# All eight gain products on GpSimd behind gates, VectorE's sums and second norms in a PSUM bank, two matmuls of zeros per group

**Profiler page.** The page is one execution under the profiler, slowest core; times in us unless marked ns, Lnnn a source line. Parts: engine busy times, 40 slices in busy tenths (PEclk is TensorE's granted clock), DMA queues, the critical chain, the costliest instruction groups (busy, mean ns, idle before and its releaser), DMA issues.

```text
span 71.9 us, 1322 instructions
## 1 busy us (share of the span) xinstructions
PE 51.9 (72%) x465; PEld 38.4 (53%) x465; DVE 60.0 (83%) x125; ACT 44.6 (62%) x60; POOL 14.7 (20%) x20
## 2 busy tenths in 40 slices
PE   3996999999998999919227993976559367459000
PEld 1335999999995897717005631661518017337000
DVE  2059936999999998999999999999999999996700
ACT  0703242083079996884888699999999995503200
POOL 1000000400030004005131048406054484000000
PEclk9999999999999999999999569999999996555555
DMA  0999993065038001900565319999929999999851
GB/s 12 287 402 406 410 410 142 9 126 92 0 67 152 0 0 29 191 3 0 109 109 137 87 46 285 202 231 270 251 45 273 284 316 207 274 265 250 320 205 55
DMA packets 4619, 12.51 MB, mean 174 GB/s; under 512 B 512, under 2 KB 640, under 8 KB 4608
## 3 DMA queue, kind: packets, MB, share of 16 engines
q0 software_dynamic: 2016, 5.51, 38.1%
q1 hardware_dynamic: 2160, 5.90, 21.7%
q10 hardware_dynamic: 432, 0.97, 3.6%
HBM read 3.72 MB, written 3.15 MB: 96 GB/s over the span
## 4 chain that ended last, share of the span: by engine, by line
DVE 35%; PE 25%; ACT 14%; issue 12%; DMA 7%; DVEq 1%; SPq 1%; ACTq 0%
ACT hidden_rounded L394 11%; DMA pixels<-in_x 7%; PE ps_ffn L578 7%; DVE centred L711 6%; DVE hidden_act L777 6%; PE ps_stats L525 6%; PE ps_ffn L500 4%; DVE result L749 4%; PE ps_hidden L558 4%; DVE hidden_q L786 3%; DVE inv_std L725 2%; DVE square_sums L718 2%; DVE inv_std L754 2%; PE ps_hidden L525 2%; ACT packed_t L385 2%
## 5 line engine op out<-in xcount | busy, mean ns | idle before, releaser
L394 ACT ACTIVATE hidden_rounded<-ps_hidden 128x1024 f16<-128x1024 f32 x24 | 23.3, 1024 | 0.9 <-PE ps_hidden L558 0.8
L558 PE MATMUL ps_hidden<-packed_t,w1q 96*128 96x512 fp8e5 x48 | 14.1, 401 | 5.5 <-ACT hidden_rounded L394 4.5
L578 PE MATMUL ps_ffn<-w2q,hidden_q 128*128 128x96 fp8e5 x192 | 11.7, 228 | 5.2 <-DVE hidden_q L786 4.8
L319 POOL DMA_DIRECT2D result<-pixels x8 | 8.2, 1019 | 34.6 <-DVE result L749 34.4
L578 PEld LDWEIGHTS ps_ffn<-w2q,hidden_q 128*128 128x128 fp8e5 x192 | 10.4, 110 | 8.4 <-DVE hidden_q L786 6.0
L404 ACT ACTIVATE ffn_rounded<-ps_ffn 128x768 f16<-128x768 f32 (+1 forms) x9 | 8.4, 934 | 6.7 <-PE ps_ffn L578 6.7
L777 DVE TENSOR_SCALAR hidden_act<-hidden_rounded,b1q 128x1024 f16<-128x1024 f16 x24 | 11.3, 490 | 0.3 <-issue 0.3
L363 ACT ACTIVATE squares<-centred 128x768 f32<-128x768 f32 (+1 forms) x9 | 6.7, 766 | 7.2 <-DVE centred L711 7.2
L558 PEld LDWEIGHTS ps_hidden<-packed_t,w1q 96*128 96x128 fp8e5 x48 | 3.9, 102 | 10.5 <-ACT hidden_rounded L394 5.5
L786 DVE TENSOR_SCALAR hidden_q<-hidden_act 128x2048 uint16<-128x2048 uint16 (+1 forms) x16 | 8.9, 563 | 0.3
L525 PE MATMUL ps_stats<-squares,fixed 128*128 128x128 f32 x72 | 9.1, 278 | 0.2 <-DVE square_sums L718 0.2
(11 more groups left out here) (46 smaller groups left out, 41.8 us busy)
## 6 DMA issues: line engine op xcount, KB each, us to landing
pixels<-in_x SPq DMA_DIRECT2D x8, 384.0 KB, 6.5
result<-pixels POOLq DMA_DIRECT2D x8, 384.0 KB, 4.6
out<-result SPq DMA_DIRECT2D x7, 384.0 KB, 3.5
result<-ffn_out POOLq DMA_DIRECT2D x6, 384.0 KB, 4.5
fixed<-in_fixed ACTq DMA_DIRECT2D x1, 497.5 KB, 5.5
out<-result ACTq DMA_DIRECT2D x1, 384.0 KB, 3.2
fixed<-in_fixed ACTq DMA_DIRECT2D x1, 64.0 KB, 3.5
```

What stands on the lines that cost most here:

```text
L319: pool.dma_start(result[:, n], pixels[:, n], accum_op=ALU.add).then_inc(s.residual[n], 16)
L394: nc.scalar.activation(hidden_rounded[:, i % HIDDEN_BUFS], ps_hidden[:, i % 2], ACT.Copy).then_inc(s.hidden_rounded, 1)
L558: last = nc.tensor.matmul(ps_hidden[:, i % 2, b * BANK:(b + 1) * BANK], w1q[:, t * P:(t + 1) * P], packed_t[:, n % 2].bitcast(E5M2)[:, b:: ...
L578: last = nc.tensor.matmul(ps_ffn[:, half, at * CQ:(at + 1) * CQ], hidden_q[:, n % 2, t, col * P:(col + 1) * P].bitcast(E5M2)[:, 0::2], w2q ...
```

**Old kernel.**

- median of 3 executions: 73.88 us (73.87 to 75.79)
- the profiled execution: own time: 73.69 us
- the profiled execution: span, first to last instruction: 71.9 us
- mean granted TensorE clock: 0.892 of full
- DMA packets: 4619, 12.51 MB
- HBM read, written: 3.72 MB, 3.15 MB

**Task.**

```python
# x: (8, 24, 64, 64) f32; C = 24 channels, HIDDEN = 96
x = x + conv(ln_c(x))            # ln_c: normalised over the channels, eps 1e-6
t = tokens(x)                    # (8, 4096, 24)
t = t + ffn(ln_t(t), W1, b1, W2, b2)   # ln_t: over the channels, eps 1e-5
# conv(v) = v * V / (V + 1e-6); V counts, for each pixel, the walks that visit it.
#   The length of their steps depends on a Sobel map of v's mean over the channels. That mean
#   is zero up to rounding, and then V is a fixed pattern, so V / (V + 1e-6) is a constant "share".
# ffn: operands rounded to 5 exponent and 2 mantissa bits, sums to 5 and 10:
def qlinear(x, W, b):
    y = q_acc(einsum('bsk,nk->bsn', q_mul(x), q_mul(W)))
    return q_acc(y + q_mul(b))
h = relu(qlinear(x, W1, b1)); y = qlinear(h, W2, b2)
```

**Patch.**

1. Products. All eight are made on GpSimd (`conv` in its block), each ahead of its `add_pixels`, and each behind a gate, a wait on a semaphore of VectorE's work that the product doesn't need: `norm2` 1 and 2 for groups 0 and 1, `hidden_act` 3, `hidden_q` 2, `hidden_act` 6 and 7, `hidden_q` 7, `hidden_act` 13 for groups 2 to 7 (`hidden_act` counts the `bias_relu` calls, three a group; `hidden_q` the `quantise_hidden` calls, two a group). The adding DMAs stand in a new order between them.
2. `channel_sums` and `norm2` move from SBUF to a PSUM bank `ps_values`, which only VectorE touches. The squares of units 2 and 3 are summed in `ps_ffn` instead of `ps_stats`, which is gone, and so `second_layer(0)` also waits for the last `take_var`.
3. `keep_busy(n)`: two 128x512 matmuls of zeros for each of the groups 1 to 7.
4. The late sums are cut into four pieces of six matmuls, with other work between. Group 7's second layer goes to `ps_hidden` instead of `ps_ffn`. `inverse_std`, `second_inverse` and the halves of group 7 become calls of their own, and the orders of all engines are written anew.

```diff
--- before.py
+++ after.py
@@ -77,6 +77,10 @@
 
 HIDDEN_BUFS = 4
 WARM = 11
+FILL = 2
+
+CONV_ON_POOL = [0, 1, 2, 3, 4, 5, 6, 7]
+CONV_ON_VECTOR = [n for n in range(NG) if n not in CONV_ON_POOL]
 
 ADD_BY_DMA = range(0, 6)
 ADD_ON_VECTOR = range(6, NG)
@@ -112,7 +116,8 @@
         self.inv_std2 = sem(f"inv_std2_{i}")
         self.norm2 = sem(f"norm2_{i}")
...
         ps_turned = pb("ps_turned", [P, BANK], F32)
         ps_ffn = pb("ps_ffn", [P, 2, BANK], F32)
-        ps_stats = pb("ps_stats", [P, BANK], F32)
+        ps_values = pb("ps_values", [P, BANK], F32)
+        channel_sums, norm2 = ps_values[:, 0:NG * GPIX], ps_values[:, NG * GPIX:2 * NG * GPIX]
...
         ps_square = [partial_sums(ps_hidden[:, 0], 1), partial_sums(ps_hidden[:, 1], 1)]
-        ps_square += [partial_sums(ps_stats[:], count) for count in UNIT_SIZE[2:]]
-        ps_peak = ps_stats[0:1, 0:P]
+        ps_square += [partial_sums(ps_ffn[:, 1], count) for count in UNIT_SIZE[2:]]
+        ps_peak = ps_hidden[0:1, 1, 0:P]
 
...
+            def conv(s, n):
+
+                pool.wait_ge(s.gain, unit_of(n) + 1)
+                wait_centred(pool, n, len(channel_steps(n)) - 1)
+                nc.gpsimd.tensor_tensor(result[:, n], centred[:, n], group_values(gain, n), ALU.mult).then_inc(s.conv_pool, 1)
+
...
             def first_groups(s):
+                pool.wait_ge(s.norm2, 1)
+                conv(s, 0)
                 add_pixels(s, 0)
+                pool.wait_ge(s.norm2, 2)
+                conv(s, 1)
                 add_pixels(s, 1)
+                pool.wait_ge(s.hidden_act, 3)
+                conv(s, 2)
                 add_pixels(s, 2)
+                pool.wait_ge(s.hidden_q, 2)
+                conv(s, 3)
                 add_pixels(s, 3)
+                pool.wait_ge(s.hidden_act, 6)
+                conv(s, 4)
+                add_pixels(s, 4)
+                pool.wait_ge(s.hidden_act, 7)
+                conv(s, 5)
+                add_pixels(s, 5)
                 add_ffn_by_dma(s, 0)
-                add_pixels(s, 4)
                 add_ffn_by_dma(s, 1)
-                add_pixels(s, 5)
+                pool.wait_ge(s.hidden_q, 7)
+                conv(s, 6)
+                add_pixels(s, 6)
+                pool.wait_ge(s.hidden_act, 13)
+                conv(s, 7)
                 add_ffn_by_dma(s, 2)
+                add_pixels(s, 7)
                 add_ffn_by_dma(s, 3)
                 add_ffn_by_dma(s, 4)
-                add_pixels(s, 6)
                 add_ffn_by_dma(s, 5)
-                add_pixels(s, 7)
 
...
+            def sum_late_channels(part):
+
+                if part == 0:
+                    for n in range(4, NG):
+                        pe.wait_ge(pixels_in[n], 16)
+
+                    pe.wait_ge(sums_taken, 1)
+                for c in range(part * 6, (part + 1) * 6):
                     last = nc.tensor.matmul(ps_late_channels, ident, pixels[:, 4:NG, c, :],
                                             start=(c == 0), stop=(c == C - 1))
-                last.then_inc(sums_ready, 1)
+                if part == 3:
+                    last.then_inc(sums_ready, 1)
...
+            def keep_busy(s, n):
+
+                if n < NG - 1:
+                    pe.wait_ge(s.ffn_rounded, n)
+                else:
+                    pe.wait_ge(s.turned_copied, NG)
+                for i in range(FILL):
+                    nc.tensor.matmul(ps_ffn[:, i % 2] if n < NG - 1 else ps_turned[:], warm[:, 0:P], warm[:], start=True, stop=True)
...
                 sum_channels(2)
                 sum_squares(0)
+                sum_squares(1)
+                sum_late_channels(0)
                 sum_channels(3)
-                sum_squares(1)
-                sum_late_channels()
-                sum_squares(2)
+                sum_late_channels(1)
                 pe.wait_ge(ident_cast, 1)
                 turn(s, 0)
-                sum_squares(3)
+                sum_late_channels(2)
                 pe.wait_ge(first_weights, 1)
                 pe.wait_ge(var_taken, 1)
                 first_layer(s, 0, 0)
+                sum_late_channels(3)
+                sum_squares(2)
                 pe.wait_ge(var_taken, 2)
                 first_layer(s, 0, 1)
+                sum_squares(3)
+                turn(s, 1)
+                first_layer(s, 0, 2)
                 sum_squares(4)
-                first_layer(s, 0, 2)
...
+                keep_busy(s, 6)
                 second_layer(s, 6)
+                keep_busy(s, 7)
                 find_peak()
-                second_layer(s, 7)
+                second_layer(s, 7, 0)
+                second_layer(s, 7, 1)
...
```

286 lines of the change are left out of this document (154 added, 132 removed).

**Effect.** Run time went down by 3.5%.

The changed kernel takes **71.42 us** (median of 5, 71.06 to 72.74) against 73.87 us of the kernel before on the same chip (median of 5), a ratio of 0.965 with a 95% interval of 0.959 to 0.970. The forecast was 71.8 us, range 70.2 to 74.4. Some executions of either kernel are a few per cent longer than the rest; ratios and intervals leave them out, and the profiled one of the changed kernel is one of them: it took 72.41 us with a span of 70.5, where the others have spans of 69.3 to 69.6.

The account below looks back on a forecast made before the run. VectorE bounds the kernel, DMA engines close behind. VectorE's end: 68.3 + 0.6 - 0.9 - 5.2 + 2.9 - 1.1 = 64.6; SP's last store lands at 69.4 against 71.5, -2.1, giving a median of 71.8 us, range 70.2 to 74.4.

Parts of the forecast that it names:

- The late sums' copy at 19.8: Start of the kernel: VectorE's copy of the late sums, waiting for PE, comes at 19.8 us, 0.6 later than before.
- Products 0 and 1 bring nothing, quantise(1) -0.87, six products -5.2: VectorE around the late sums' copy: first two products save nothing, quantise(1) done earlier saves 0.87 us, six later products 5.2.
- PSUM operands at 0: VectorE's centring and quantising with an operand in PSUM cost 0 us extra; upper end 0.5 us in all.
- T = 1.6: Time of one product on GpSimd: 1.6 us, a tenth above the slowest 768-element reduction; upper bound 4.8.
- The stop, +2.9: VectorE stands still under GpSimd products wherever its work behind the gate gives no cover: 2.9 us in all.
- Rival 2: No stop: GpSimd products hold VectorE only 0.8 us in all, VectorE ends at 62.5, median 70.8 us; chance 0.17.
- The waits of the end, -1.1: Group 7's end: VectorE's two waits, 0.62 and 0.47 us, go as PE may keep its clock and output uses freed banks.
- VectorE's end at 64.6: VectorE's last instruction ends at 64.6 us instead of 68.3, 3.7 earlier, by the sum of its terms.
- The stores: Kernel's end: SP's stores of groups 5 and 6 wait for POOL's last adding DMA; last landing 69.4 us, 2.1 earlier.
- a sign of being wrong: End of the kernel: the prediction listed ACT's store landing last among the signs that would show it wrong.
- Rival 3, the end eaten: End of the kernel: DMAs or a fallen clock eat the gain, no change, 72.5 to 74.8 us, middle 73.3; chance 0.25.
- Rival 4: Slower through long GpSimd products: each further us adds five stops, 76.8 us at 2.6 us a product; chance 0.16.

**Why the prediction was right, step by step.**

- **The late sums' copy at 19.8, later than before.** Direction and cause right: 20.19, with 1.41 us of waiting for PE's L552. It is 0.4 later than the sum: PE starts on the last pixels at 12.51 where I had 12.2, and takes 0.1 more for its pieces. I also held this copy to be the gate of what follows. The kernel with the late sums in one piece shows that it isn't alone: there the copy comes 1.1 earlier, and the time is 1.2 longer.
- **Products 0 and 1 bring nothing, quantise(1) -0.87, six products -5.2.** Right as counted: from the copy to the end VectorE's rows of such products fall from seven (6.08 us, the last adding included) to one (0.88).
- **PSUM operands at 0.** Right: 0.856 against 0.865 for centring, 0.943 against 0.950 for quantising.
- **T = 1.6.** Mis-sized by 0.2: 1.80 to 1.83 undisturbed. The estimate from the Trainium skill ("GPSIMD Engine Reference", section 3.1), 1.69, was nearer. It scales 2048 elements down to 768 by length alone; whether a fixed part makes up the rest no run here shows, since all products have one size.
- **The stop, +2.9.** Right in kind and sum: 2.6. By product it is 0.41 for product 2 (0.53 forecast), 0.12, 0.31 and 0.20 for 4, 5 and 6 (0.25 each), 1.56 for 7 (1.6), none for 0, 1 and 3. That the sum fits is in part luck: I let a product start 0.3 after its gate's instruction, as the DMA issues did, and it starts about 0.1 after it; T was 0.2 too short. The two errors cancel, so the product ends 1.9 after the gate in the forecast and in the trace. Rival 2, no stop, is out. But one stop isn't worth its length: product 7's is slack against ACT.
- **The waits of the end, -1.1.** Right: the two L866 at 61.77 have no wait, and 24 matmuls took 1.19 at the full clock. In the kernel with group 5 on VectorE the clock fell earlier, and both waits were back, 0.25 and 0.60. That the zeros keep the clock was only supposed and isn't settled. The two profiles without them speak against it: the clock was at full under the last second layer in both, and fell in the middle in one alone. The mean clocks of all executions speak for it: 0.846 to 0.952 without zeros, 0.950 to 0.968 with them.
- **VectorE's end at 64.6.** It is 63.47. 0.4 later for the copy and 0.3 less stop leave 1.2 us that no term had: `bias_relu`. From the copy to the end its 24 instructions take 10.95 us before, from start to next start, and 11.58 after, of which 1.87 are stops: 9.71, 1.24 less. Before, `quantise_hidden` often stands straight behind the `bias_relu` whose result it reads. VectorE's timeline of before shows both cases:

```profile
50.06 0.47 DVE L777 TENSOR_SCALAR hidden_act<-hidden_rounded,b1q 128x1024 f16<-128x1024 f16 x1
50.57 0.43 DVE L786 TENSOR_SCALAR hidden_q<-hidden_act 128x1024 uint16<-128x1024 uint16 x1
50.91 0.48 DVE L777 TENSOR_SCALAR hidden_act<-hidden_rounded,b1q 128x1024 f16<-128x1024 f16 x1
51.30 0.55 DVE L796 TENSOR_TENSOR ffn_out<-ffn_rounded,b2q 128x768 f16<-128x768 f16 x1
```

  A reader of the result starts 0.51 behind, any other instruction 0.39. In the new order there is mostly something between them: ten such pairs before, two after, which gives 8 x 0.12 = 0.9 of the 1.24. The rest are two instructions of before, at 44.94 and 55.09, that were 0.3 longer together, each under a DMA issue of POOL (44.74, 54.85). I had costed the new order of VectorE's instructions at nothing without comparing the pairs.
- **The stores: last adding DMA at 59.3, landing 64.9; store 6 at 65.6, landing 69.4.** Right in mechanism for this execution: 58.19, 64.72, 65.12, 70.1. The issue was 1.1 earlier, as VectorE was, but its landing took 6.5 where I had 5.6, so it landed as forecast; store 6 took 5.0 where I had 3.8. This execution is 1 us above the median, so both sizes may be too long for the others; the profile with store 6 first has 6.2 and, for its last store, 3.8. The median is 0.4 below the forecast and not 1.1, the miss in VectorE's end, because that end isn't what closes the kernel. But the mechanism isn't the only one: in the two kernels without zeros the adding DMA landed sooner, after 3.9 and 4.7, and ACT's store closed the kernel, which I had as landing first, at 67.9, and whose landing last I had named as a sign of being wrong.
- **Rival 3, the end eaten.** Half of it was there: VectorE ended 4.8 us earlier and the last landing came 1.4 earlier in the profiled executions, 2.45 in the medians. Its low clock didn't come.
- **Rival 4.** Not entered, T being 1.82; its slope, 5 for each us of T, was 5.7 in the kernel with double products.

What stays open: how much the zeros are worth between 0 and 1 us, what makes the last adding DMA take from 3.9 to 6.5 us, and what made the profiled execution of after 1 us longer than the median.

The changed kernel isn't the best of its kind. With store 6 ahead of store 5 it takes 70.33 us, with group 5 added by VectorE 70.45, with that and product 7 on VectorE 70.28: ratios of 0.952 to 0.955 to the kernel before, against 0.965.
